# Variance products in four column groups of the array, and six reorderings, in a fused recurrent mixer and gated feed-forward kernel

### What is the reference?

```python
xn = _layernorm(x)
proj = xn @ in_proj_w.T                    # gate, xs, B, C, dt
xBC = silu(conv(xBC, conv_w) + conv_b)     # depthwise, 4 taps
y = ssd(xs, A, B, C, D, dt, dt_bias)       # decayed scores, chunk states, carried state
g = y * silu(gate)
gg = g.reshape(b, l, G, GS)                # G = 8, GS = 1024
var = mean(gg * gg, axis=-1, keepdims=True)
s = (gg * rsqrt(var + EPS)).reshape(b, l, INTER) * norm_w @ out_w.T
f = silu(xn @ W_base.T + b_base + routed_low_rank(xn))   # top 2 of 8 experts
out = x + s * f
```

### What was edited?

It does the following.

- Variance. Before, each of eight 128-token chunks of sqa was the weight and one column of ones the moving operand, so the result came out by token. Now 32 columns of ones are the weight in each of four column groups of the array, and 256 tokens of sqa move through each, so one product gives 32 equal rows. ScalarE copies the result to SBUF, and TensorE turns it with two transposes in the middle of output tile 2 (tile 4 in the last group); VectorE reads the turned values.
- Prologue. ScalarE normalises tiles 0 to 3 with a scale and a bias, VectorE tiles 4 to 7; dt's first half needs only the first four low parts. The base product of tile 3 follows hT. The halving for the feed-forward tanh moves into its input.
- Group 0. The load of dn goes ahead of the cumulated rows, the second half of the scores is taken first, and a wait for a memset goes away.
- Group ends. The last tile's low part of the output weights (low_out) moves behind the next low_first. In the last group two more output tiles (four in all) have their first half ahead of the group's end, and the carry goes before the decayed scores in the last pair.
- End. The factor and x are loaded whole, into the place of the normalised input, once the last projection is made; GpSimd works out oacc times factor plus x ahead of the last output, and VectorE does two steps a tile.

```diff
@@ -26,6 +26,7 @@
 EPS = 1e-5
+VR = 32
 E_, R_ = 8, 16
@@ -118,8 +121,9 @@
                  + [("proj", 0, 0), ("proj", 1, 1), ("proj", 2, 4), ("proj", 3, 5)]
-                 + [("base", m, FF_BANKS[m]) for m in range(4)]
+                 + [("base", m, FF_BANKS[m]) for m in range(3)]
                  + [("hT", f, f) for f in range(2)]
+                 + [("base", 3, FF_BANKS[3])]
                  + [("T", 0, 4), ("T", 1, 5)]
@@ -188,8 +192,12 @@
                 hb = slice(b * NC // 2, (b + 1) * NC // 2)
-                pool.wait_ge(s_ve, b + 1)
+                pool.wait_ge(s_ve, 1 + 2 * b)
                 pool.tensor_tensor(rstd[:, hb], ve[:, hb], mhalf[:, hb], ALU.pow).then_inc(s_rstd, 1)
+                if b == 0:
+                    pool.wait_ge(s_ve, 2)
+                    pool.wait_ge(s_rstd, 1)
+                    pool.tensor_tensor(shift[:, hb], shift[:, hb], rstd[:, hb], ALU.mult).then_inc(s_rstd, 1)
             for n, (lo, raw, hi) in enumerate(((wral, wra, wrah), (wbl, wb, wbh))):
@@ -229,14 +237,14 @@
                     pe.wait_ge(s_const, 2)
-                pe.wait_ge(s_xn, m + 1)
+                pe.wait_ge(s_xn[2 * m // NC], m % (NC // 2) + 1)
                 return turn(bank("x", m), [xin[:, m, k * P:(k + 1) * P] for k in range(KT)])
...
                     pe.wait_ge(s_lo, 1)
-                    pe.wait_ge(s_xl, NC)
+                pe.wait_ge(s_xl, (h + 1) * NC // 2)
                 return three(bank("dt", h), [(wt[:, k * P:(k + 1) * P], xt[:, k, h * HALF:(h + 1) * HALF])
@@ -308,7 +316,16 @@
             hi(0, wdth, wdt, s_wd)
+            def scaled(m):
+                act.wait_ge(s_x[m], 16)
+                act.wait_ge(s_rstd, 2)
+                act.activation(xin[:, m, :], xin[:, m, :], ACT.Identity, bias=shift[:, m:m + 1],
+                               scale=rstd[:, m:m + 1]).then_inc(s_xn[0], 1)
+
+            scaled(0)
             for m in range(NC):
+                if m + 1 < NC // 2:
+                    scaled(m + 1)
                 made(act, "x", m)
@@ -319,7 +336,7 @@
                     act.wait_ge(s_f2, m - 1)
-                act.activation(th[:, m % 2, :], ff[:, m, :], ACT.Tanh, scale=0.5).then_inc(s_th, 1)
+                act.activation(th[:, m % 2, :], ff[:, m, :], ACT.Tanh).then_inc(s_th, 1)
@@ -370,11 +389,11 @@
             take(1, 1)
-            tanh_conv(1)
             ahead(3)
...
                 act.copy(hwT[:, f * HALF:(f + 1) * HALF], bank("hT", f)).then_inc(s_hw, 1)
+            tanh_conv(1)
             for m in range(NC):
@@ -397,11 +416,15 @@
                 dve.tensor_scalar(ve[:, hb], mv[:, hb, 1], EPS, None, ALU.add).then_inc(s_ve, 1)
-            for m in range(NC):
-                dve.wait_ge(s_rstd, 1 + 2 * m // NC)
-                dve.tensor_scalar(xin[:, m, :], xin[:, m, :], mv[:, m, 0:1], rstd[:, m:m + 1],
-                                  ALU.subtract, ALU.mult).then_inc(s_xn, 1)
-            for m in range(NC):
+                if b == 0:
+                    dve.tensor_scalar(shift[:, hb], mv[:, hb, 0], -1.0, None, ALU.mult).then_inc(s_ve, 1)
+            for m in range(NC // 2):
+                lo_part(dve, m)
+                dve.wait_ge(s_rstd, 3)
+                n = m + NC // 2
+                dve.tensor_scalar(xin[:, n, :], xin[:, n, :], mv[:, n, 0:1], rstd[:, n:n + 1],
+                                  ALU.subtract, ALU.mult).then_inc(s_xn[1], 1)
+            for m in range(NC // 2, NC):
                 lo_part(dve, m)
@@ -495,7 +518,7 @@
                 made(dve, "ffn", m)
-                dve.tensor_tensor(ff[:, m, :], bank("ffn", m), bb[:, :], ALU.add).then_inc(s_ff, 1)
+                dve.scalar_tensor_tensor(ff[:, m, :], bank("ffn", m), 0.5, bb[:, :], ALU.mult, ALU.add).then_inc(s_ff, 1)
@@ -503,7 +526,7 @@
-            dve.wait_ge(s_bt, 32)
+            dve.wait_ge(s_half, 3)
             take_T(0)
@@ -587,14 +612,15 @@
         var_made, var_out, rs_made = sem("var_made", 1), sem("var_out", 1), sem("rs_made", 1)
+        var_rows, var_turned = sem("var_rows", 1), sem("var_turned", 1)
         ow_hi = sem("ow_hi", NP)
...
         const = sem("const")
-        fin_in = [sem("fin_in0"), sem("fin_in1")]
-        fin_mul, fin_add = sem("fin_mul"), sem("fin_add")
+        fin_in = sem("fin_in")
+        fin_rest, fin_add = sem("fin_rest"), sem("fin_add")
         fin_st = [sem("fin_st0"), sem("fin_st1")]
@@ -627,7 +653,7 @@
         LAST_BANKS = (0, 1, 4, 5, 3, 6, 2, 0)
-        FRONT = 4
+        FRONT, FRONTS = 4, 4
         VAR_BANK = 7
@@ -652,7 +678,7 @@
         def front_high(m):
-            return wh[:, 0, :] if m else gh[:, 0:FRONT * P]
+            return wh[:, m - 1, :] if m else gh[:, 0:FRONT * P]
@@ -693,7 +719,6 @@
                 if first:
-                    sp.wait_ge(const[0], 1)
                     sp.wait_ge(stored, 16 * (3 + NC))
@@ -701,9 +726,9 @@
                              .broadcast_to([P, NC, GH])).then_inc(sc_in[0], 16)
+                sp.dma_start(dn[:, :, :], d["dn"][g]).then_inc(dn_in[0], 16)
                 for h in range(2):
                     load_cum(g, 0, h)
-                sp.dma_start(dn[:, :, :], d["dn"][g]).then_inc(dn_in[0], 16)
                 if not first:
@@ -729,20 +754,12 @@
             group(G - 1, False, True)
+            need(sp, projected, G - 1, 2 * NT)
+            sp.dma_start(g2_end, d["g2"].rearrange("m p f -> p m f")).then_inc(fin_in[0], 16)
+            sp.dma_start(x_end, d["x"].rearrange("m p f -> p m f")).then_inc(fin_in[0], 16)
             for m in range(NC):
-
-                if m == 0:
-                    need(sp, y_done, G, 0)
-                    need(sp, x_turned, G, 0)
-                if m >= 2:
-                    sp.wait_ge(fin_add[0], m - 1)
-                sp.dma_start(xc[:, 0, sl(m % 2)], d["g2"][m]).then_inc(fin_in[m % 2][0], 16)
-                sp.dma_start(xc[:, 1, sl(m % 2)], d["x"][m]).then_inc(fin_in[m % 2][0], 16)
-                if m >= 1:
-                    sp.wait_ge(fin_add[0], m)
-                    sp.dma_start(d["out"][m - 1], th[:, sl((m - 1) % 2)]).then_inc(fin_st[(m - 1) % 2][0], 16)
-            sp.wait_ge(fin_add[0], NC)
-            sp.dma_start(d["out"][NC - 1], th[:, sl((NC - 1) % 2)]).then_inc(fin_st[(NC - 1) % 2][0], 16)
+                sp.wait_ge(fin_add[0], m + 1)
+                sp.dma_start(d["out"][m], th[:, sl(m % 2)]).then_inc(fin_st[m % 2][0], 16)
             for i in range(2):
@@ -826,6 +843,8 @@
                     decayed_scores(g, p, 1)
+                    if last and p + 1 == NP:
+                        low_front(g, 3)
                     if p + 1 == NP:
@@ -838,9 +857,11 @@
                         low_out(g, p - 2)
+                    if last and p + 3 == NP:
+                        low_front(g, 0)
                     if last and p + 2 == NP:
-                        low_front(g, 0)
                         low_front(g, 1)
+                        low_front(g, 2)
@@ -848,13 +869,20 @@
             add_sq(G, NP - 1, 1, 1)
+
+            def rest(m):
+
+                need(pool, out_added, G - 1, 0)
+                pool.tensor_tensor(oacc[:, m, :], oacc[:, m, :], g2_end[:, m, :], ALU.mult).then_inc(fin_rest[0], 1)
+                pool.wait_ge(fin_rest[0], 2 * m + 1)
+                pool.tensor_tensor(oacc[:, m, :], oacc[:, m, :], x_end[:, m, :], ALU.add).then_inc(fin_rest[0], 1)
+
+            pool.wait_ge(fin_in[0], 32)
+            for m in range(3):
+                rest(m)
             norm(G, 1)
-            for m in range(NC - 1):
-                pool.wait_ge(fin_mul[0], m + 1)
-                if m >= 2:
-                    pool.wait_ge(fin_st[m % 2][0], 16 * (m // 2))
-                pool.tensor_tensor(th[:, sl(m % 2)], acc[:, sl(m % 2)], xc[:, 1, sl(m % 2)], ALU.add)\
-                    .then_inc(fin_add[0], 1)
+            for m in range(3, NC):
+                rest(m)
@@ -885,9 +913,16 @@
                 need(pe, sq_added, g, 2 * NP, back)
                 need(pe, y_done, g, 2 * NP, back)
-                for m in range(NC):
-                    mm = pe.matmul(bank(VAR_BANK)[:, m:m + 1], sqa[:, chunk(m)], ones[:, :], start=True, stop=True)
+                for q in range(P // VR):
+                    mm = pe.matmul(bank(VAR_BANK)[q * VR:(q + 1) * VR, 0:2 * CS], ones[:, :],
+                                   sqa[:, 2 * q * CS:2 * (q + 1) * CS], start=True, stop=True)
                 did(mm, var_made)
+
+            def turn_var(g, back):
+                need(pe, var_rows, g, 1, back)
+                for t in range(2):
+                    mm = pe.transpose(bank(VAR_BANK)[:, (2 + t) * CS:(3 + t) * CS], sqb[:, 0, chunk(t)], ident[:, :])
+                did(mm, var_turned)
             def output_tiles(g, m, last, some):
@@ -897,14 +932,17 @@
                     elif m == 0:
                         need(pe, ow_lo_dve, g, p - OW_POOL + 1)
```

(118 more changed lines are left out.)

### Where does the old version spend its time?

One profiled execution on the slowest core, in us unless ns is written; L12 is line 12 of the kernel. 1 busy time (PEld: TensorE's weight loads), 2 busy tenths in 40 slices (PEclk: granted clock), 3 DMA queues, 4 the chain that ended last, 5 costly groups with the idle time before them and its releaser, 6 DMA issues.

```text
span 1674.8 us, 28895 instructions
## 1 busy us (share of the span) xinstructions
PE 1639.5 (98%) x9960; PEld 1378.3 (82%) x9960; DVE 1359.0 (81%) x2232; ACT 1170.1 (70%) x2449; POOL 982.9 (59%) x733
## 2 busy tenths in 40 slices
PE   6999999999999999999999999999999999999988
PEld 5778888888888888888888888888888888888876
DVE  6769995899849998499976998589984999849994
ACT  4278973799638994499826896379963899449980
POOL 4047871588516883178813786158851688318872
PEclk9999999999999999999999999999999999999999
DMA  3152221322122221223113222132212222122204
GB/s 127 60 205 89 83 63 33 124 98 90 52 78 88 87 83 39 101 83 101 51 39 120 89 96 68 36 107 95 89 52 82 89 82 84 39 101 95 83 29 148
DMA packets 78625, 140.58 MB, mean 84 GB/s; under 512 B 18320, under 2 KB 20368, under 8 KB 77328
## 3 DMA queue, kind: packets, MB, share of 16 engines
q1 hardware_dynamic: 78480, 138.73, 25.0%
HBM read 132.41 MB, written 6.30 MB: 83 GB/s over the span
## 4 chain that ended last, share of the span: by engine, by line
PE 87%; DVE 4%; issue 2%; POOL 1%; DMA 1%; ACT 1%; SPq 0%; DVEq 0%; POOLq 0%; ACTq 0%
PE ps L880 45%; PE ps L902 18%; PE ps L976 7%; PE ps L987 6%; PE ps L965 6%; PE ps L951 3%; DVE ow_r L1343 1%; PE ps L889 1%; PE ps L933 1%; DVE gT_r L1348 1%; DMA cb<-cum_rows 0%; PE ps L939 0%; DVE ps L1329 0%; DVE prev L1309 0%; DVE acc L1251 0%
## 5 line engine op out<-in xcount | busy, mean ns | idle before, releaser
L880 PE MATMUL ps<-xnT_hi,wh 128*128 128x512 f32 x1128 | 463.1, 411 | 0.3 <-PEq L47 0.3
L880 PE MATMUL ps<-xnT_hi,wl 128*128 128x512 f32 x1128 | 443.0, 393 | 0.0
L880 PE MATMUL ps<-xnT_lo,wh 128*128 128x512 f32 x1128 | 441.3, 391 | 0.0
L1084 ACT ACTIVATE lm<-cb,sTg 128x128 f32<-128x128 f32 x1024 | 325.5, 391 | 118.5 <-PE ps L902 115.3
L762 POOL TENSOR_TENSOR xdl<-xdt,sTg 128x512 f32<-128x512 f32 x128 | 161.2, 1259 | 283.0 <-issue 206.1
L1251 DVE SCALAR_TENSOR_TENSOR acc<-ps,cpar,acc 128x1023 f32<-128x1023 f32 (+2 forms) x213 | 272.7, 1280 | 34.2 <-ACT acc L1064 29.1
L880 PEld LDWEIGHTS ps<-xnT_hi,wl 128*128 128x128 f32 x1128 | 211.7, 188 | 47.2
L756 POOL TENSOR_TENSOR wl<-wraw,wh 128x512 fp32r<-128x512 f32 x140 | 181.4, 1296 | 114.7 <-ACT wh L1057 114.7
L880 PEld LDWEIGHTS ps<-xnT_hi,wh 128*128 128x128 f32 x1128 | 212.6, 188 | 38.7 <-issue 1.9
L880 PEld LDWEIGHTS ps<-xnT_lo,wh 128*128 128x128 f32 x1128 | 212.8, 189 | 38.0
L786 POOL TENSOR_TENSOR sqa<-sqa,sqb 128x512 f32<-128x512 f32 x112 | 181.4, 1622 | 95.5 <-ACT sqb L1097 95.5
(11 more groups left out here) (208 smaller groups left out, 3069.5 us busy)
## 6 DMA issues: line engine op xcount, KB each, us to landing
cb<-cum_rows SPq DMA_DIRECT2D x128, 512.0 KB, 3.8
wraw<-wt_in SPq DMA_DIRECT2D x144, 256.0 KB, 3.4
ow<-owt_in SPq DMA_DIRECT2D x8, 2048.0 KB, 7.6
xin<-x_in SPq DMA_DIRECT2D x8, 256.0 KB, 4.4
ffn_factor<-ff SPq DMA_DIRECT2D x8, 256.0 KB, 2.0
xc<-ffn_factor SPq DMA_DIRECT2D x8, 256.0 KB, 2.8
xc<-x_in SPq DMA_DIRECT2D x8, 256.0 KB, 3.0
out<-th SPq DMA_DIRECT2D x8, 256.0 KB, 2.0
```

Of the source, the lines that this page charges most:

```text
L880: mm = pe.matmul(bank(proj_bank(n, h)), wt[:, n % 3, k * P:(k + 1) * P], xt[:, k, sl(h)], start=i == 0, stop=i == 3 * KT - 1)
L1084: i = act.activation(lm[:, 2 * h + a, chunk(c)], cb[:, a, chunk(cc)], ACT.Relu, bias=sT[:, 0, cc, 2 * p + a:2 * p + a + 1], scale=-1.0)
```

### What were the times without the change?

| | before |
|---|---|
| time, median of 3 runs | 1676.08 us (1676.04 to 1677.58) |
| profiled execution, own time | 1676.49 us |
| profiled execution, span | 1674.8 us |
| TensorE (PE) busy | 1639.5 us, 98% |
| VectorE (DVE) busy | 1359.0 us, 81% |
| ScalarE (ACT) busy | 1170.1 us, 70% |
| GpSimd (POOL) busy | 982.9 us, 59% |
| granted TensorE clock, mean | 0.999 |

### Did it help?

New time over old: 0.9905, so faster.

| | before | after |
|---|---|---|
| time, median | 1676.06 us (1675.84 to 1677.58) | 1660.92 us (1660.28 to 1661.21) |
| ratio, 95% interval | | 0.9905 (0.9889 to 0.9920) |
| span of the profiled execution | 1674.8 us | 1659.5 us |
| TensorE busy | 1639.5 us | 1632.8 us |

The change took 15.1 us off, 0.9%. The prediction had 1658 us, with 1652 to 1667 as its range.

The account below looks back on a forecast made before the run. TensorE, busy in 98% of the span, was taken to bound the kernel. Terms 6.5 + 5.5 + 4 + 3.5 = 19.5 us, with 18 taken off for other waits, gave 1658 us, range 1652 to 1667.

Parts of the forecast that it names:

- The variance: At eight group ends: four overlapping quarter products at 0.6 us plus turns at 0.3, saving about 0.8 us each, 6.5 in all.
- fixed tail: After TensorE's last outputs: 7.7 us to the span's end, cut to 4.2 by preloading and two VectorE steps, 3.5 less.
- 1 us for GpSimd's operations: In the slower case of 1680 us: GpSimd's sixteen closing operations put 1 us on the end; slower had chance 0.03.
- The start: Prologue: ScalarE scaling four tiles and dt starting on half the low parts bring 3 us, part of 5.5.
- the order around hT: Prologue: the base product put behind hT covers TensorE's 1.4 us wait for hwT.
- Group 0, the first: Reordered scores and parameter load bring an estimated 1 us more, counted within the 5.5.
- The group ends: Two further front pieces and moved low parts fill perhaps 4 us of the 5.5 us waits for gT and their neighbours.
- The prediction's discount of 1.5 us: On the whole sum: some of the 19.5 us will be met by other waits, so 18 is taken off.

### Why was the prediction right, and which of its steps missed?

The direction and the size were right: 18 us off were forecast, 15.1 were measured. The steps did not all hold. Two gave 2.7 us more than their terms in the sum and the others 6.8 less, so that the total came this close is in part luck.

**Main cause.** The largest part of the gain is the variance on four column groups: its products take 0.57 us of TensorE's queue instead of 1.81, eight times, and with the two turns and the switches the queue gets 7.85 us shorter. With the old variance put back alone the kernel took 1667.25 us instead of 1660.92. The second part, of nearly the same size in time, is the new end: with the old end put back alone it took 1667.02 us.

**The variance alone gives only part of its gain, which the prediction did not see.** It read the 7.7 us behind TensorE's last output as a fixed tail and cut it to 4.2. In the kernel before, the end was a chain of its own. It began with rs, the scale made from the last variance, and went through factor, addition, store and reload of two buffers, 27.9 us for eight tiles, while TensorE's four outputs behind the last variance take only 22.2. So the variance alone, on the kernel before, brought TensorE's last product 8.9 us forward and the time only 4.9 us: the tail from the start of that product grew from 8.0 to 12.2 us. With everything new but the end, the tail was 11.9 us. Preloading factor and x takes the reloads out, and the tail is 5.3 us. The sum's 3.5 us for this step measured 2.7 between the two traces; taken away alone the new end was worth 6.1.

**The new end is still a chain of its own, on GpSimd.** In the changed kernel's trace the chain that ended last leads from rs through ten GpSimd operations on oacc (factor and x for the last five tiles, 17.6 us from 1638.62), and not through TensorE, whose last product ended at 1654.60. The last steps (timeline of GpSimd and VectorE):

```profile
1654.66 1.59 POOL L878 TENSOR_TENSOR oacc<-oacc,xnT_hi 128x512 f32<-128x512 f32 x1
1656.34 0.69 DVE L1525 TENSOR_TENSOR th<-acc,oacc 128x512 f32<-128x512 f32 x1 [0.55 <-POOL oacc L878]
```

With the old variance and the new end, where TensorE's last product comes 6.7 us later, the chain runs through TensorE and the tail is 4.4 us, near the 4.2 forecast. The other 0.9 us goes with GpSimd's chain ending last once the variance is short; the forecast had named 1 us for GpSimd's operations only on its way to a slower kernel. This is one reason why the variance, put back, cost 6.3 us of time and not the 7.85 of the queue.

**The variance: right, a little low.** The step said that neighbouring column groups overlap, since sixteen products on two column halves took 1.90 us, and put four quarters at 0.6 us and the turns at 0.3, for 6.5 us in all. Measured: 0.57 us for the quarters, 0.23 for the turns and 7.85 in all; the step took the old variance at 1.69 us, and from its first product to the next output product it is 1.81. The overlap is shown, not only argued: with all four products sent to one column group they took 1.85 us of the queue and the kernel 1670.1 us. The Trainium skill says the same in "TensorE: Matmul & The Clock Gate", section "Why this matters for your kernels": outputs of at most 32 columns, each at its own 32 partitions, run at the same time, and it gives 2.38 times for three tiles. The traces agree: 1.85 to 0.57 is 3.2 times for four float32 tiles.

**The start: missed.** The step gave 3 us to the normalisation shared with ScalarE and 1.4 to the order around hT. The start did come: the first products began at 10.9 us instead of 12.3, and the dt products at 18.4 instead of 20.2. Nothing of it reached the mixer, which began at 89.5 us against 89.1; with the old prologue put back alone the kernel took 1661.5 us, no change. In the traces the gain is lost in VectorE's dt chain, in one instruction. In the kernel before and after, in this order (timeline of GpSimd and VectorE):

```profile
20.68 4.63 POOL L195 TENSOR_TENSOR wbl<-wb,wbh 128x2048 fp32r<-128x2048 f32 x1 [0.45 <-ACT wbh L308]
24.18 1.68 DVE L411 SCALAR_TENSOR_TENSOR du<-dv 128x512 f32<-128x512 f32 x1
```

```profile
21.71 4.60 POOL L203 TENSOR_TENSOR wbl<-wb,wbh 128x2048 fp32r<-128x2048 f32 x1 [0.45 <-ACT wbh L316]
22.30 4.56 DVE L434 SCALAR_TENSOR_TENSOR du<-dv 128x512 f32<-128x512 f32 x1
```

The same VectorE instruction starts 1.9 us earlier and ends 1.0 us later, 0.55 us behind the end of GpSimd's wbl (the low part of a weight) in both traces (25.31 and 25.86, 26.31 and 26.86). Brought forward, it only meets more of wbl, and wbl itself comes no earlier. All five traces with the new prologue show the VectorE instruction at 4.46 to 4.56 us, the three with the old one at 1.68 to 2.55; wbl began at 21.7 to 22.0 us in the five, in which ScalarE scales four tiles before it casts wbl's input, and at 20.7 to 21.8 in the three. No run moved wbl away, so that the start would gain without it is not shown. The Trainium skill describes this in "SBUF — State Buffer", section "SBUF: two separate sides": a VectorE operation with two SBUF inputs and a GpSimd operation hold one shared pair of ports as an exclusive lock, and whoever comes second waits for the whole of the other. The trace agrees, with the four ends above.

When the routing weights met the low-rank values, VectorE was 0.24 us ahead (hs began at 54.74 us against 54.98), and hs itself then took 2.77 us instead of 1.71, beside another GpSimd operation of 1.42. TensorE, now without the work that had covered this, waited 2.1 us for hs. With the fourth base product put back ahead of that wait, the wait moved to VectorE's next result, 2.5 us, and the time was 1661.5 us.

On top of that the granted clock fell in the changed kernel's trace (windows: us, busy time and instructions of each engine, clock, DMA share, GB/s):

```profile
55.00:57.00 2.00, 0.46 (x2) 0.02 (x1) 2.00 (x7) 0.66 (x2) 1.27 (x1) 1.00 0.00 0
57.00:59.00 2.00, 1.44 (x11) 1.34 (x12) 1.93 (x4) 0.74 (x2) 0.66 (x4) 0.98 0.00 0
59.00:61.00 2.00, 2.00 (x6) 1.63 (x5) 1.97 (x2) 0.33 (x1) 0.00 (x0) 0.50 0.00 0
```

That is 1.2 GHz instead of 2.4 after the 2.1 us wait, with products 0.43 us apart instead of 0.23, about 1.5 us for eight of them. It is not the main cause of the miss. With the new prologue the mixer began at 89.5 to 90.3 us in the three traces in which the clock fell, and at 88.3 and 88.6 us in the two in which it stayed at full speed; with the old prologue it began at 88.2 to 89.1 us in three traces. So even at full clock little or nothing of the 4.4 us arrived.

**Group 0, the first: right in kind, small in the sum.** The step put the reordered scores and the earlier load of dn (a small parameter) at 1 us. TensorE's waits of 0.7, 0.7 and 0.4 us in the first group are gone, and that stretch is 2.4 us shorter (2.3 with the old variance put back, 150.66 us against 152.97). No run took it apart further, and the stretch varies: 151.0 us with the old prologue and all else new, and 152.4 with only the variance new.

**The group ends: wrong for seven of them, short in the last.** The step gave 4 us for the 5.5 us of waits for gT's low parts and their neighbours. At the seven group ends in the middle the wait for gT_r was 0.50 us and is now a wait of 0.60 us for ow_r: moving the last low part of the output weights behind it only made that the last to come. With the old variance put back a period took 198.37 us against 198.38 before, so all reorderings together gain nothing there. In the last group they gained 2.8 us (1429.21 to 1660.88 us against 1432.33 to 1666.81): five waits of TensorE, 4.8 us in all, became two, 2.6 us in all.

Together: 7.85 (variance) + 2.3 (group 0) + 2.8 (last group) + 2.7 (tail) - 0.4 (start) = 15.25 us, and the spans differ by 15.3. In the sum these stood at 6.5, 1, 4, 3.5 and 4.4 (3, 1.4 and 1 make 5.4, where it has 5.5). The prediction's discount of 1.5 us for waits that would turn up was too small, because the 4.4 us of its start came to nothing.

### What carries over to other kernels?

Sums over the partitions are cheap with the ones as the weight in four column groups, if someone turns the result; the price here is one copy on another engine and two turns, 0.23 us of TensorE's queue in the midst of other products. Before an engine's last instruction is taken for the end, follow the chain that ended last from the point where the last stage can begin: an end that reloads buffers tile by tile can be longer than the work of the bounding engine beside it (27.9 us against 22.2 here), and then both have to be shortened. Follow it again after the change: here the end then hung on GpSimd. An earlier start pays only if the engine that carries the chain is free to use it: see what runs on GpSimd at the new time of each VectorE instruction.

### What did the runs show of the hardware that was not expected?

- A VectorE instruction of 128x512 with two SBUF inputs took 1.68 us or 4.56 us, by how much of a GpSimd operation on SBUF it met; both times it ended 0.55 us behind that operation.
- The granted clock fell to 0.50 in three of five traces with the same prologue, after a wait of TensorE of 2.1 us (twice) and of 2.5 us; in the other two, with waits of 2.1 and 2.4 us, it stayed at 1.00. What decides it stays open. Eight products of 512 columns that took 3.60 us at full clock took 5.29 us where most of them fell in the stretch at 0.50.
- Two transposes in the midst of float32r products held the next product back by 0.13 us, and the one behind it by a further 0.1 us.
